# A linear-attention layer on one Trainium2 core: x statistics spread over the projections, norms between products, the next batch's first transpose moved, the first batch ahead of the weights

## The chip, the core and the metric

The kernel is one program on one core of a Trainium2 chip. It has TensorE (PE, matmuls and transposes), VectorE (DVE), ScalarE (ACT), GpSimd (POOL) and SyncE (SP), which here issues the transfers; each runs its own instruction list in order and meets the others through semaphores. Sums and transposes of PE land in eight PSUM banks. The metric is the device time of the whole program in microseconds, lower is better.

## What is computed

Four layers with residuals; x is 8 x 1024 x 256, fp32.

```python
x = x + attn_a(layernorm(x))     # a state space layer
x = x + ffn(layernorm(x))        # experts
x = x + attn_b(layernorm(x))     # linear attention: the layer of the change
x = x + ffn(layernorm(x))

# attn_b, H = 16 heads of 16
q = silu(x @ Wq.T); k = silu(x @ Wk.T); v = silu(x @ Wv.T)
f = log_sigmoid(x @ Wf.T)
k = k / max(norm(k), 1e-12)
def step(S, inp):
    qt, kt, vt, ft = inp
    S = exp(ft) * S + kt[:, None] * vt[None, :]
    return S, qt @ S
gate = sigmoid(x @ Wg1.T @ Wg2.T)
o = layernorm_without_bias(o * gate) * ln_w
return o @ Wo.T
```

## The kernel before

The layers run one after another; the linear attention (`gla_layer`) takes the stretch from 1743.5 to 2669 us of the span. Each layer object `Mem` has a list of semaphores, and `Mem.start` (L77) raises each of the 72 of this layer by one on SP and then holds all engines at a barrier.

The layer goes batch by batch (B = 8), each with 1024 tokens in C = 8 chunks of 128. Function `run` (L1409) gives every engine the same frame: `first()`, which prepares batch 0; `project(0)`; a loop over b in 0 to 5 with `chunks(b)` and `project(b + 1)`; then `chunks(6)`, `project(7)`, `chunks(7)` and `last()`. `project` makes q, k, v and the gate of one batch, chunk by chunk, and finishes the output of the batch before. `chunks` runs the recurrence in chunk form, and in its gaps prepares x of the next batch.

In the first part, `first()`: DVE waits for the ten weight loads (semaphore `s_w`), scales WoT by ln_w (L1964), then takes the statistics of x of batch 0 (`moments`: eight bn_stats at L1976 and seven small operations), ACT makes the root (`root`, L1706 to L1708), DVE `inverse_root` and `norm_x` (L2011), PE transposes the normed tiles (`turn_x`, L1491), ACT copies them out (`turned_x`, L1721), PE makes the narrow product for decay and gate (`narrow`, L1501), and so on to `sum_f` (L1521).

In `project`, for each chunk PE makes two products (qk at L1565, v and gate at L1571 and L1574), ACT takes three tanh (L1793 to L1801), DVE forms q, k (L2075, L2077) and v (L2085), POOL squares k (`square`, L1904). DVE sums the squares over each head in two parts (L2096), after chunk 5 those of chunks 0 to 3, after chunk 7 those of 4 to 7. `moments` of the next batch stands after chunk 6. At the end stands a chain of small operations: `n2h` (L2103, L2104) on DVE, `nl` (L1819) on ACT, `sF` and `dF` (L2111, L2113) on DVE, the k weights on ACT (L1822); then DVE makes `inverse_root` and four `norm_x` of the next batch.

In `chunks`, for each chunk c: PE transposes q and k of chunk c + 1 (L1555), makes the products S (L1639), transposes or narrows something of the next batch, makes `intra(c - 1)` (L1606) and `inter(c - 1)` (L1616), turns back (L1626) and makes U (L1663). ACT makes sixteen exponentials, the decay products Dg (L1843), copies `intra(c - 1)` out (`copy_intra`, L1831), copies q and k (L1774, L1776), then copies out what PE made of the next batch. DVE multiplies S by Dg into Ag, four times (L2145), and does the output of chunk c - 1; in chunks 0 and 1 it norms x tiles 4 to 7. POOL weighs k (L1930), adds the causal mask to the decay rows, four operations a chunk (`mask`, L1894), and moves the state (L1936, L1946).

The order on every engine is the order of the code. A plan of the banks (L1376 to L1407) names who uses a bank in turn; within the chunks everything prepared for the next batch goes through bank 7, one after another: {x0, x1, x2, g0, x3, g1, zf, FT0, FT1}. A producer waits until the reader before it in the same bank has released it: PE at the head of `turn_x`, by ACT's release at the end of `turned_x` (L1724).

```python
early = {0: ["x0"], 1: ["x1"], 2: ["x2"], 3: ["x3"], 4: ["g1"], 5: ["zf"], 6: ["FT0"]}
late = {2: ["g0"], 6: ["FT1"]}
```

## Time and profile before

| | before |
|---|---|
| three runs, median (lowest to highest) | 3383.15 us (3380.73 to 3385.68) |
| the profiled execution | 3383.41 us |
| its span | 3381.6 us |
| the linear attention in it | 1743.5 to 2669 us |

The span runs from the first to the last recorded instruction; 1.8 us of the execution lie around it. Read the profile by stage: a batch is a `project` of about 41 us and `chunks` of about 69 us. A row of the timeline gives the start, the length in microseconds, the engine, line, operation and operands, how often, and in brackets the idle time of the engine ahead of it and what ended that. The granted clock of PE is 1.00 at its full 2.4 GHz.

### The profile page before, as it was taken

Reading aid. Unit: us, or ns where it says so; the run is one execution under the profiler, and the core shown is the slowest. Engines: PE = TensorE matmul, PEld = TensorE weight load, DVE = VectorE, ACT = ScalarE, POOL = GpSimd, SP = SyncE. Lnnn points to the kernel's source line nnn. Section 1 sums busy time; section 2 is a strip of 40 time slices with the busy share of each in tenths; the row PEclk is TensorE's granted clock in tenths of the full one; section 3 lists DMA queues with packets and bytes.
Section 4 is the critical chain, followed back from the end, with each engine's and each line's share of the span. In section 5 each row is a group of like instructions: output and inputs, shape, how many; then the busy total and the mean of one; then the engine's idle time right before and its main releaser. Section 6 shows DMA issues by size and latency. Waiting matters only on the chain. (4 is left out here: it accounts for less than half of the span.)

```text
span 3381.6 us, 48410 instructions
## 1 busy us (share of the span) xinstructions
PE 2812.2 (83%) x16340; PEld 2035.0 (60%) x16340; DVE 1764.0 (52%) x2690; ACT 1729.3 (51%) x3845; POOL 1596.2 (47%) x1408
## 2 busy tenths in 40 slices
PE   4888888888875499999957887888788629999998
PEld 2444444444443388888845555555555418888887
DVE  7999999999995111111016666666666621111110
ACT  4888888888865311111116567655766651111111
POOL 4889988988864311111105455544564360111111
PEclk8999999999996699999978898888888759999999
DMA  4663222222215611123012344234422371321110
GB/s 145 176 178 104 70 69 76 70 69 75 70 63 202 215 72 71 71 72 125 16 52 104 110 128 152 82 96 126 152 82 85 129 248 74 111 88 71 71 71 16
DMA packets 162067, 343.07 MB, mean 101 GB/s; under 512 B 16711, under 2 KB 110346, under 8 KB 153632
## 3 DMA queue, kind: packets, MB, share of 16 engines
q1 hardware_dynamic: 142656, 289.09, 26.0%
q0 software_dynamic: 17920, 50.50, 4.3%
q8 instruction: 144, 2.36, 0.3%
q14 instruction: 99, 0.81, 0.1%
q10 hardware_dynamic: 1248, 0.31, 0.0%
HBM read 228.92 MB, written 115.12 MB: 102 GB/s over the span
## 5 line engine op out<-in xcount | busy, mean ns | idle before, releaser
L611 POOL TENSOR_TENSOR ssm_hh<-ssm_hh,ssm_crep 128x1024 f32<-128x1024 f32 x256 | 605.0, 2366 | 124.1 <-DVE ssm_hh L772 119.3
L772 DVE TENSOR_TENSOR_SCAN ssm_hh<-ssm_Ad,ssm_slot 128x1024 f32<-128x1024 f32 x256 | 584.1, 2282 | 20.6 <-DVE ssm_slot L766 0.5
L349 PE MATMUL ssm_yps<-ssm_hh,ssm_diag 128*128 128x512 f32 x1024 | 503.4, 596 | 12.6 <-POOL ssm_hh L611 12.4
L485 ACT ACTIVATE ssm_vT<-ssm_xn,ssm_BT 128x256 f32<-128x256 f32 x960 | 407.7, 496 | 0.0
L339 PEld LDWEIGHTS ssm_slot<-g_ident,ssm_vT 128*128 128x128 f32 x2048 | 231.2, 142 | 291.9 <-DVE ssm_hh L772 145.5
L339 PE MATMUL ssm_slot<-g_ident,ssm_vT 128*128 128x128 f32 x2048 | 298.5, 280 | 90.7 <-DVE ssm_hh L772 59.5
L475 ACT ACTIVATE ssm_Ad<-ssm_delta,ssm_negA 128x1024 f32<-128x1024 f32 x256 | 293.8, 1148 | 136.7 <-DVE ssm_hh L772 128.5
L1894 POOL TENSOR_TENSOR gla_Fr<-gla_Fr,gla_later 128x512 f32<-128x512 f32 x256 | 320.1, 1282 | 86.4 <-DMA gla_Fr<-gla_frow 86.2
L1158 ACT ACTIVATE f1e_h<-f1e_psH 128x512 f32<-128x512 f32 x160 | 95.5, 597 | 492.2 <-PE f1e_psH L1126 492.2
L1158 ACT ACTIVATE f2e_h<-f2e_psH 128x512 f32<-128x512 f32 x160 | 95.5, 597 | 491.9 <-PE f2e_psH L1126 491.9
L766 DVE SCALAR_TENSOR_TENSOR ssm_slot<-ssm_Ad,ssm_slot 128x1024 f32<-128x1024 f32 x256 | 309.5, 1209 | 25.9 <-PE ssm_slot L339 21.5
L1167 POOL DMA_INDIRECT xmid<-f1e_out,f1e_idx x80 | 78.8, 985 | 510.8 <-DVE f1e_out L1193 486.3
L1167 POOL DMA_INDIRECT out_x<-f2e_out,f2e_idx x80 | 78.8, 985 | 510.2 <-DVE f2e_out L1193 498.0
L1843 ACT ACTIVATE gla_Dg<-gla_Fr,gla_sF 128x128 f32<-128x128 f32 x1024 | 306.1, 387 | 11.1 <-ACT gla_xnT L1721 4.5
L1193 DVE SCALAR_TENSOR_TENSOR f2e_out<-f2e_psO,f2e_rows 128x256 f32<-128x256 f32 x80 | 35.0, 479 | 502.1 <-PE f2e_psO L1137 502.1
L1193 DVE SCALAR_TENSOR_TENSOR f1e_out<-f1e_psO,f1e_rows 128x256 f32<-128x256 f32 x80 | 35.0, 479 | 502.1 <-PE f1e_psO L1137 502.1
L1126 PE MATMUL f1e_psH<-f1e_xT,f1w 128*128 128x256 f32 x1280 | 284.6, 381 | 0.0
L1126 PE MATMUL f2e_psH<-f2e_xT,f2w 128*128 128x256 f32 x1280 | 284.1, 380 | 0.0
L1137 PE MATMUL f1e_psO<-f1w,f1e_h 128*128 128x256 f32 x1280 | 282.6, 379 | 0.0
L1137 PE MATMUL f2e_psO<-f2w,f2e_h 128*128 128x256 f32 x1280 | 282.6, 379 | 0.0
L1137 PEld LDWEIGHTS f1e_psO<-f1w,f1e_h 128*128 128x128 f32 x1280 | 243.2, 190 | 33.0
L1137 PEld LDWEIGHTS f2e_psO<-f2w,f2e_h 128*128 128x128 f32 x1280 | 243.2, 190 | 33.0
(324 smaller groups left out, 4454.1 us busy)
## 6 DMA issues: line engine op xcount, KB each, us to landing
ssm_crep<-ssm_crows SPq DMA_DIRECT2D x128, 512.0 KB, 3.7
gla_Fr<-gla_frow SPq DMA_DIRECT2D x64, 1024.0 KB, 4.6
slots<-g_zero SPq DMA_DIRECT2D x54, 771.0 KB, 10.3
f1e_rows<-slots SPq DMA_DIRECT2D x40, 514.0 KB, 10.1
f2e_rows<-slots SPq DMA_DIRECT2D x40, 514.0 KB, 10.2
f1w<-in_W SPq DMA_DIRECT2D x16, 1024.0 KB, 7.9
f2w<-in_W SPq DMA_DIRECT2D x16, 1024.0 KB, 7.8
g_xres<-in_x SPq DMA_DIRECT2D x8, 1024.0 KB, 11.7
```

What stands on the lines that cost most here:

```text
L339: last = nc.tensor.transpose(slot[t % 2][:, q * P:(q + 1) * P], vT[N % 2][:, q, c * P:(c + 1) * P], g.ident[:, :])
L349: last = nc.tensor.matmul(yps[:, c, h * HALF:(h + 1) * HALF], diag[:, k, :], hh[t % RING][:, h * HALF:(h + 1) * HALF], start=(n == 0), sto ...
L475: a.activation(Ad[t % 3][:, :], delta[b % 2][:, c, :], ACT.Exp, scale=negA[:, c, n:n + 1]).then_inc(s_ad, 1)
L485: ins = a.activation(vT[N % 2][:, q, :], xn[b % 2][:, q, :], ACT.Copy, scale=BT[b % 2][:, q % 2, q // 2, n:n + 1])
L611: p_.tensor_tensor(hh[t % RING][:, :], hh[t % RING][:, :], crep[N % 3][:, :], ALU.mult).then_inc(s_hc, 1)
L766: v.scalar_tensor_tensor(slot[t % 2][:, :], Ad[t % 3][:, :], -1.0, slot[t % 2][:, :], ALU.add, ALU.mult).then_inc(s_u, 1)
L772: v.tensor_tensor_scan(hh[t % RING][:, :], Ad[t % 3][:, :], slot[t % 2][:, :], 0.0, ALU.mult, ALU.add).then_inc(s_h, 1)
L1126: last = nc.tensor.matmul(bank[:, half * BLK:(half + 1) * BLK], w1[e % 2][:, c, f * P:(f + 1) * P], xT[k % 2][:, c, :], start=(c == 0), st ...
L1137: last = nc.tensor.matmul(psO[k % 2][:, j * D:(j + 1) * D], h[k % 2][:, f, j * P:(j + 1) * P], w2[k // NB % 2][:, f, :], start=(f == 0), s ...
L1158: a.activation(h[k % 2][:, 2 * q:2 * q + 2, :], psH[q][:, :].rearrange("p (f t) -> p f t", f=2), ACT.Relu).then_inc(s_h, 1)
L1843: last = a.activation(Dg[r][:, u, :], Fr[c % RF][:, h, :], ACT.Exp, bias=sF[:, c * H + h:c * H + h + 1])
L1894: ins = p_.tensor_tensor(part, part, later[:, :].unsqueeze(1).broadcast_to([P, HG, P]), ALU.add)
```

## The change

1. `Mem.start` deals the 72 increments over SP, ACT, DVE and PE in turn.
2. In `first()`, PE's `turn_x`, ACT's `root` and `turned_x` and DVE's statistics, root and norms of batch 0 stand ahead of the wait for the weights; DVE's work on WoT (`weights`) stands behind `decay(0)`, and PE's wait for it behind `sum_f`.
3. In `project`, DVE takes the statistics of the next x one tile after each of chunks 0 to 4 and three after chunk 5; the seven small operations of `moments` stay after chunk 6. The squares are summed in three parts: chunks 0 to 3 after chunk 5, 4 and 5 after chunk 6, 6 and 7 at the end.
4. The norms of tiles 0 to 3 of the next x move from the end of `project` into chunk 0, one behind each product Ag.
5. x0 of the next batch: PE's `turn_x(0)` moves from behind the S products of chunk 0 to behind U0, ACT's `turned_x(0)` from the end of chunk 0 to behind the sixteen exponentials of chunk 1.

```diff
--- before.py
+++ after.py
@@ -76,8 +76,10 @@
     def start(self):
 
-        for s in self.ordinary:
-            self.nc.sync.sem_inc(s, 1)
+        nc = self.nc
+        engines = (nc.sync, nc.scalar, nc.vector, nc.tensor)
+        for n, s in enumerate(self.ordinary):
+            engines[n % len(engines)].sem_inc(s, 1)
         if self.ordinary:
             self.nc.all_engine_barrier()
@@ -1384,8 +1386,8 @@
-        early = {0: ["x0"], 1: ["x1"], 2: ["x2"], 3: ["x3"], 4: ["g1"], 5: ["zf"], 6: ["FT0"]}
-        late = {2: ["g0"], 6: ["FT1"]}
+        early = {1: ["x1"], 2: ["x2"], 3: ["x3"], 4: ["g1"], 5: ["zf"], 6: ["FT0"]}
+        late = {0: ["x0"], 2: ["g0"], 6: ["FT1"]}
@@ -1641,7 +1643,7 @@
                         if key is not Banks.LAST:
-                            if c < 4:
+                            if 0 < c < 4:
                                 turn_x(b + 1, key, c)
@@ -1664,7 +1666,9 @@
                             last.then_inc(banks.full_sem(key, f"U{c}"), 1)
                         if key is not Banks.LAST:
-                            if c == 2:
+                            if c == 0:
+                                turn_x(b + 1, key, 0)
+                            elif c == 2:
                                 narrow(b + 1, key, 0)
@@ -1674,15 +1678,15 @@
                 def first():
 
-                    pe.wait_ge(s_w, 16 * len(loads) + 1)
-                    pe.wait_ge(s_pre, 2)
                     for jp in range(4):
                         turn_x(0, None, jp)
+                    pe.wait_ge(s_w, 16 * len(loads) + 1)
                     for h in range(2):
                         narrow(0, None, h)
                     turn_z(0, None)
                     for h in range(2):
                         sum_f(0, None, h)
+                    pe.wait_ge(s_pre, 2)
@@ -1843,7 +1847,9 @@
                         if key is not Banks.LAST:
-                            if c == 3:
+                            if c == 1:
+                                turned_x(b + 1, key, 0)
+                            elif c == 3:
                                 narrowed(b + 1, key, 0)
@@ -1852,7 +1858,7 @@
                         if key is not Banks.LAST:
-                            if c < 4:
+                            if 0 < c < 4:
                                 turned_x(b + 1, key, c)
@@ -1865,10 +1871,10 @@
                     a.preload_act_table_set("natural_log_exp_and_others")
-                    a.wait_ge(s_w, 16 * len(loads) + 1)
                     root(0)
                     for jp in range(4):
                         turned_x(0, None, jp)
+                    a.wait_ge(s_w, 16 * len(loads) + 1)
@@ -1957,24 +1963,30 @@
-                v.wait_ge(s_w, 16 * len(loads) + 1)
-                v.memset(v2[:, C * D:], 0.0).then_inc(c0.sem, 1)
-                c0.count()
-                for c in range(DC):
-                    v.tensor_scalar(WoT[:, c, :], WoT[:, c, :], lnw[:, c:c + 1], None, ALU.mult).then_inc(c0.sem, 1)
+
+                def weights():
+                    v.wait_ge(s_w, 16 * len(loads) + 1)
+                    v.memset(v2[:, C * D:], 0.0).then_inc(c0.sem, 1)
                     c0.count()
-                v.wait_ge(s_dv, c0.n + 1)
-                v.sem_inc(s_pre, 1)
-                pre = c0.n
-                PER = 2
+                    for c in range(DC):
+                        v.tensor_scalar(WoT[:, c, :], WoT[:, c, :], lnw[:, c:c + 1], None, ALU.mult).then_inc(c0.sem, 1)
+                        c0.count()
+                    v.wait_ge(s_dv, c0.n + 1)
+                    v.sem_inc(s_pre, 1)
+
+                PER = 3
+
+                def stats_x(b, js):
+                    v.wait_ge(s_xl, b * 16 + 16 + 1)
+                    for j in js:
+                        ins = v.bn_stats(g.st[:, bass.ds(b * TB + j, 1), :], g.xres[:, bass.ds(b * TB + j, 1), :])
+                        if j == C - 1:
+                            ins.then_inc(s_mom, 1)
...
@@ -2064,6 +2076,13 @@
+
+                    def sum_sq(c0, c1):
+                        some = slice(c0 * H, c1 * H)
+                        v.wait_ge(e_sq.sem, e_sq.after(b, c1 - 1))
+                        v.tensor_reduce(n2[:, some], sq[:, some, :], AX.X, ALU.add).then_inc(t_.sem, 1)
+                        t_.count()
+
@@ -2090,13 +2109,15 @@
-                        if c in (5, 7):
-                            some = slice(0, 4 * H) if c == 5 else slice(4 * H, 8 * H)
-                            v.wait_ge(e_sq.sem, e_sq.after(b, 3 if c == 5 else 7))
-                            v.tensor_reduce(n2[:, some], sq[:, some, :], AX.X, ALU.add).then_inc(t_.sem, 1)
-                            t_.count()
-                        if c == 6 and more:
-                            moments(b + 1)
+                        if more and c < 6:
+                            stats_x(b + 1, (c,) if c < 5 else (5, 6, 7))
+                        if c == 5:
+                            sum_sq(0, 4)
+                        elif c == 6:
+                            sum_sq(4, 6)
+                            if more:
+                                moments(b + 1)
+                    sum_sq(6, 8)
                     v.wait_ge(t_.sem, t_.here() + 1)
@@ -2113,7 +2134,6 @@
                     if more:
                         inverse_root(b + 1)
-                        norm_x(b + 1, key, range(4))
@@ -2144,6 +2164,8 @@
                                             ALU.mult).then_inc(banks.free_sem(key, f"S{c}{r}"), 1)
+                            if c == 0 and key is not Banks.LAST:
+                                norm_x(b + 1, key, (r,))
                             if c and r == 2:
@@ -2162,10 +2184,12 @@
                 def first():
 
+                    stats_x(0, range(C))
                     moments(0)
                     inverse_root(0)
                     norm_x(0, None, range(8))
                     decay(0)
+                    weights()
```

ACT, from the end of chunk 0 to `copy_intra(0)` in chunk 1, in the loop over the batches. L1774 and L1776 are the copies of q and k, L1721 is `turned_x`, L1843 the decay products, L1831 `copy_intra`. Before:

```order
L1774 ACTIVATE gla_qT1<-gla_bank4 128x256
L1776 ACTIVATE gla_kT1<-gla_bank4,gla_pair 128x256 x2
...
L1721 ACTIVATE gla_xnT<-gla_bank7 128x2x256
...
L1843 ACTIVATE gla_Dg0<-gla_Fr1,gla_sF 128x128 x4
L1843 ACTIVATE gla_Dg1<-gla_Fr1,gla_sF 128x128 x4
...
L1843 ACTIVATE gla_Dg2<-gla_Fr1,gla_sF 128x128 x4
...
L1843 ACTIVATE gla_Dg3<-gla_Fr1,gla_sF 128x128 x4
...
L1831 ACTIVATE gla_tv<-gla_bank5 128x512
```

and now:

```order
L1778 ACTIVATE gla_qT1<-gla_bank4 128x256
L1780 ACTIVATE gla_kT1<-gla_bank4,gla_pair 128x256 x2
...
L1847 ACTIVATE gla_Dg0<-gla_Fr1,gla_sF 128x128 x4
L1847 ACTIVATE gla_Dg1<-gla_Fr1,gla_sF 128x128 x4
...
L1847 ACTIVATE gla_Dg2<-gla_Fr1,gla_sF 128x128 x4
...
L1847 ACTIVATE gla_Dg3<-gla_Fr1,gla_sF 128x128 x4
...
L1725 ACTIVATE gla_xnT<-gla_bank7 128x2x256
...
L1835 ACTIVATE gla_tv<-gla_bank5 128x512
```

`turned_x(0)`, which fills xnT from bank 7, now stands behind the exponentials and directly ahead of `copy_intra(0)`. The exponentials are shown once for each of the four tiles Dg.

PE in chunk 0, from the last S product to the transposes of q and k for chunk 1; L1491 is `turn_x`, L1663 is U. Before:

```order
L1639 MATMUL gla_bank3<-gla_qT0,gla_kT0 128x128
...
L1491 MATMUL gla_bank7<-g_ident,gla_xn0 128x128 x2
...
L1491 MATMUL gla_bank7<-g_ident,gla_xn1 128x128 x2
...
L1663 MATMUL gla_bank6<-gla_v2,gla_ktil0 128x128 x2
...
L1555 MATMUL gla_bank4<-g_ident,gla_qh 128x128 x2
L1555 MATMUL gla_bank4<-g_ident,gla_kh 128x128 x2
```

and now:

```order
L1641 MATMUL gla_bank3<-gla_qT0,gla_kT0 128x128
...
L1665 MATMUL gla_bank6<-gla_v2,gla_ktil0 128x128 x2
...
L1493 MATMUL gla_bank7<-g_ident,gla_xn0 128x128 x2
...
L1493 MATMUL gla_bank7<-g_ident,gla_xn1 128x128 x2
...
L1557 MATMUL gla_bank4<-g_ident,gla_qh 128x128 x2
L1557 MATMUL gla_bank4<-g_ident,gla_kh 128x128 x2
```

`turn_x(0)` has moved behind U0. `turn_x(1)` is still behind the S products of chunk 1 and ahead of `intra(0)`, in the same bank 7.

DVE from the end of the projections into chunk 0; L2011 is `norm_x`, L2145 the products Ag. Before:

```order
L2011 TENSOR_SCALAR gla_xn0<-g_xres,g_mean,g_rstd 128x256
L2011 TENSOR_SCALAR gla_xn1<-g_xres,g_mean,g_rstd 128x256
L2011 TENSOR_SCALAR gla_xn2<-g_xres,g_mean,g_rstd 128x256
L2011 TENSOR_SCALAR gla_xn3<-g_xres,g_mean,g_rstd 128x256
...
L2145 TENSOR_TENSOR gla_Ag0<-gla_bank0,gla_Dg0 128x512
L2145 TENSOR_TENSOR gla_Ag0<-gla_bank1,gla_Dg1 128x512
L2145 TENSOR_TENSOR gla_Ag0<-gla_bank2,gla_Dg2 128x512
L2145 TENSOR_TENSOR gla_Ag0<-gla_bank3,gla_Dg3 128x512
L2154 TENSOR_TENSOR gla_th1<-gla_bank6,gla_bmask 128x256
```

and now:

```order
L2165 TENSOR_TENSOR gla_Ag0<-gla_bank0,gla_Dg0 128x512
L2023 TENSOR_SCALAR gla_xn0<-g_xres,g_mean,g_rstd 128x256
L2165 TENSOR_TENSOR gla_Ag0<-gla_bank1,gla_Dg1 128x512
L2023 TENSOR_SCALAR gla_xn1<-g_xres,g_mean,g_rstd 128x256
L2165 TENSOR_TENSOR gla_Ag0<-gla_bank2,gla_Dg2 128x512
L2023 TENSOR_SCALAR gla_xn2<-g_xres,g_mean,g_rstd 128x256
L2165 TENSOR_TENSOR gla_Ag0<-gla_bank3,gla_Dg3 128x512
L2023 TENSOR_SCALAR gla_xn3<-g_xres,g_mean,g_rstd 128x256
L2176 TENSOR_TENSOR gla_th1<-gla_bank6,gla_bmask 128x256
```

The four norms now alternate with the four products; the last norm stands ahead of the product with the mask of heads (L2154, now L2176).

## Rows read from the trace of the kernel before

**Rows 1.** Windows by stage: busy of each engine, PE's granted clock (PEclk), DMA share, GB/s.

```profile
core 0: us, PE busy (x) PEld busy (x) DVE busy (x) ACT busy (x) POOL busy (x), PEclk, DMA share, GB/s
1887.70:1928.80 41.10, 37.06 (x151) 23.32 (x154) 28.70 (x79) 17.11 (x41) 12.96 (x15) 0.97 0.06 23
1928.80:1997.70 68.90, 54.20 (x688) 39.84 (x688) 44.11 (x86) 56.29 (x171) 44.08 (x45) 0.85 0.52 159
```

**Rows 2.** Semaphore increments by line: durations in ns, least, median, most; first and last start.

```profile
L80 SPq EVENT_SEMAPHORE  x72: 17/17/17, 1738.7 to 1743.3; - x72
...
L2081 DVEq EVENT_SEMAPHORE  x64: 49/50/50, 1780.9 to 2591.3; - x64
```

**Rows 3.** DMA issue (us to landing last), and timeline of the start, DVE and PE.

```profile
g_xres<-xmid SPq DMA_DIRECT2D x1, 1024.0 KB, 5.4
...
1753.46 0.33 DVE L1964 TENSOR_SCALAR gla_WoT<-gla_WoT,gla_lnw 128x256 f32<-128x256 f32 x1 [26.89 <-issue]
...
1754.20 2.71 DVE L1976 BATCH_NORM_STATS2 g_st<-g_xres 128x6 f32<-128x256 f32 x8
...
1763.49 4.66 PE L1501 MATMUL gla_bank<-gla_xnT,gla_Wgf 128*48 128x512 f32 x8
```

**Rows 4.** Timeline, batch 1, end of the projections, DVE and ACT.

```profile
1920.94 2.71 DVE L1976 BATCH_NORM_STATS2 g_st<-g_xres  x8 [0.47 <-DVE gla_v L2085]
...
1926.48 1.22 DVE L2096 TENSOR_REDUCE gla_n<-gla_Ag 128x64 f32<-128x1024 f32 x1 [0.15 <-POOL gla_Ag L1904]
...
1929.76 3.87 DVE L2011 TENSOR_SCALAR gla_xn<-g_xres,g_mean,g_rstd 128x256 f32 x4
...
1928.09 0.31 ACT L1819 ACTIVATE gla_nl<-gla_n2h 128x128 f32<-128x128 f32 x1 [1.18 <-DVE gla_n2h L2104]
```

**Rows 5.** Timeline, batch 0, end of the projections and chunk 1, DVE and ACT.

```profile
1807.76 1.23 DVE L2103 TENSOR_SCALAR gla_n2h<-gla_n 128x64 f32<-128x64 f32 x1
...
1810.25 0.31 ACT L1819 ACTIVATE gla_nl<-gla_n2h 128x128 f32<-128x128 f32 x1 [2.60 <-DVE gla_n2h L2104]
...
1813.15 4.77 ACT L1843 ACTIVATE gla_Dg<-gla_Fr,gla_sF 128x128 f32<-128x128 f32 x16
...
1829.09 0.60 ACT L1831 ACTIVATE gla_tv<-gla_bank 128x512 f32<-128x512 f32 x1 [2.19 <-PE gla_bank L1606]
```

**Rows 6.** Timeline, batch 1, chunks 0 and 1, ACT, DVE and POOL.

```profile
1929.59 4.78 ACT L1843 ACTIVATE gla_Dg<-gla_Fr,gla_sF 128x128 f32<-128x128 f32 x16
...
1935.57 0.60 ACT L1721 ACTIVATE gla_xnT<-gla_bank 128x512 f32<-128x512 f32 x1 [0.21 <-ACT gla_kT L1776]
1936.36 4.79 ACT L1843 ACTIVATE gla_Dg<-gla_Fr,gla_sF 128x128 f32<-128x128 f32 x16 [0.19 <-ACT gla_xnT L1721]
1941.05 0.57 ACT L1831 ACTIVATE gla_tv<-gla_bank 128x512 f32<-128x512 f32 x1
...
1933.55 2.47 DVE L2145 TENSOR_TENSOR gla_Ag<-gla_bank,gla_Dg 128x512 f32<-128x512 f32 x4
...
1930.89 5.10 POOL L1894 TENSOR_TENSOR gla_Fr<-gla_Fr,gla_later 128x512 f32<-128x512 f32 x4
```

**Rows 7.** Timeline, batch 7, chunks 0 and 1, ACT.

```profile
2596.39 4.76 ACT L1843 ACTIVATE gla_Dg<-gla_Fr,gla_sF 128x128 f32<-128x128 f32 x16
...
2602.34 4.78 ACT L1843 ACTIVATE gla_Dg<-gla_Fr,gla_sF 128x128 f32<-128x128 f32 x16 [0.20 <-ACT gla_kT L1776]
```

**Rows 8.** Chunk 3 of batch 1, chunk 1 of batch 2: timeline and windows, as in rows 1.

```profile
1957.43 0.66 PE L1491 MATMUL gla_bank<-g_ident,gla_xn 128*128 128x128 f32 x4
...
1959.17 0.60 ACT L1831 ACTIVATE gla_tv<-gla_bank 128x512 f32<-128x512 f32 x1 [2.49 <-PE gla_bank L1606]
...
1957.40:1959.20 1.80, 1.80 (x41) 1.40 (x38) 1.67 (x3) 0.03 (x1) 1.80 (x3) 1.00 0.83 328
...
2049.45 1.11 PE L1491 MATMUL gla_bank<-g_ident,gla_xn 128*128 128x128 f32 x4
...
2052.50 0.60 ACT L1831 ACTIVATE gla_tv<-gla_bank 128x512 f32<-128x512 f32 x1 [0.45 <-PE gla_bank L1606]
...
2049.40:2052.50 3.10, 3.10 (x41) 2.23 (x38) 1.98 (x3) 2.65 (x11) 2.38 (x2) 0.53 0.02 5
```

More of the change, by code:

```diff
@@ L1959, in _ @@
                 c0 = Tally(s_dv)
-                v.wait_ge(s_w, 16 * len(loads) + 1)
-                v.memset(v2[:, C * D:], 0.0).then_inc(c0.sem, 1)
-                c0.count()
-                for c in range(DC):
-                    v.tensor_scalar(WoT[:, c, :], WoT[:, c, :], lnw[:, c:c + 1], None, ALU.mult).then_inc(c0.sem, 1)
-                    c0.count()
-                v.wait_ge(s_dv, c0.n + 1)
-                v.sem_inc(s_pre, 1)
-                pre = c0.n
-                PER = 2
+                pre = 1 + DC
+                def weights():
+                    v.wait_ge(s_w, 16 * len(loads) + 1)
+                    v.memset(v2[:, C * D:], 0.0).then_inc(c0.sem, 1)
+                    c0.count()
+                    for c in range(DC):
[10 more added lines that the diff above has]
+                            ins.then_inc(s_mom, 1)
                 def moments(b):
                     n_ = Tally(s_mom, b * 10)
-                    v.wait_ge(s_xl, b * 16 + 16 + 1)
                     st1 = g.st[:, bass.ds(b * TB, TB), :]
-                    for j in range(C):
-                        ins = v.bn_stats(g.st[:, bass.ds(b * TB + j, 1), :], g.xres[:, bass.ds(b * TB + j, 1), :])
-                    ins.then_inc(n_.sem, 1)
                     v.wait_ge(n_.sem, n_.count() + 1)
```

## The prediction

> **What bounds the kernel now.** Read the stages first, then the timelines around the places that the change touches. The two rows of [rows 1] are one batch's projections and its eight chunks. In the projections PE is busy 37.06 of 41.10 us. In the chunks no engine is full, but ACT, with 56.29 of 68.90 us, is the fullest, and its rows follow each other almost without a gap: its instruction order is the clock of a chunk. So a microsecond counts where it moves PE in the projections or ACT in the chunks, and in the stretches between, where one small operation hands over to the next. There are three of these: the start of the linear attention, the tail of a projection, and chunk 1. Times below are from the start of the span. The sum is made against the profiled execution, 3383.41 us; the median is 3383.15, 0.3 us less, so I take no step between them. About 0.2% (6.8 us) is what a measurement can tell from no change.
>
> **1. The increments at the start.** SP gives 72 of them between 1738.7 and 1743.3 us [rows 2], 4.6 us, 64 ns each of which 17 are the instruction. Now each of four engines gives 18. On DVE the same kind takes 50 ns, 33 more, so I estimate 97 ns each there: 18 x 0.097 = 1.8 us. Gain 2.8 us; bounds 3.4 (18 at SP's pace) and 0 (if the barrier behind them waits for something else, such as the layer before).
>
> **2. The first batch before the weights.** x of batch 0 is issued at 1743.57 and lands after 5.4 us, at 1749.0. DVE reads it only at 1754.20, after its work on WoT at 1753.46 [rows 3]. In front of that, everything waits for the ten weight loads. Now the statistics start at the landing: gain 5.2 us. From there to PE's narrow product at 1763.49 nothing needs a weight; it comes to 1758.3, when the weights (landed by 1753.46) are there. The work on WoT goes behind `decay`; it is about 0.6 us on DVE, while PE sums f, and is needed a whole batch later, so it costs nothing; if that cover failed, 0.6. PE's clock is the uncertain part: if it rises at the same absolute time rather than after the same work, up to 1.7 us of the gain (my estimate: half of 3.5 us of transposes) is lost. I take 5.2, range 3.5 to 5.2.
>
> **3. The tail of a projection, batches 1 to 6.** Before, eight statistics (2.71 us at 1920.94) lie ahead of chunk 7's products on DVE; the last reduction comes at 1926.48 and takes 1.22 us, and ACT waits 1.18 us for its result before it takes `nl` at 1928.09 [rows 4]. The statistics go to chunks 0 to 5, where the stage is PE's and each costs 0.34 us (2.71/8); the last reduction is half as long. DVE is then ready some 3 us earlier (2.71 + 0.6), so ACT is bound by itself and starts at 1928.09 - 1.18 = 1926.9. Gain 1.18 a batch, 7.1 for six. What is late next is ACT's own row of copies behind its table load, so the other 2 us of DVE's gain are worth nothing. Lower bound: 0.6 (if the seven small operations, which stay in chunk 6 behind a new wait for POOL's square of chunk 5, hold back q and k of chunk 7). Batch 7 has no next x: 0.
>
> **4. Batch 0.** Here POOL runs eight masks in a row beside DVE's tail, and `n2h`, a small operation, takes 1.23 us [rows 5], as long as a mask; ACT waits 2.60 us for `n2h`. With the 2.71 us out of the way ACT is bound by its own end: gain 2.6. In chunk 1 `copy_intra(0)` runs 1829.09 - 1813.15 = 15.9 us after the first decay product, because Ag0, whose products set free what chunk 1's decay products overwrite, stood behind four norms that met the masks. With the norms between the products that wait goes, and part 5's 14.5 us holds instead: gain 1.4. Together 4.0, range 2 to 5.
>
> **5. x0 later: the new wait.** This is the dear part. x0 and x1 share bank 7. In after, ACT empties x0 only behind chunk 1's sixteen decay products. PE's `turn_x(1)` stands behind the S products of chunk 1 and ahead of `intra(0)`, and it now waits for that. Behind it on PE: `intra(0)`, `inter(0)`, the turning back, U1; and ACT's own `copy_intra(0)`, its next instruction, waits for `intra(0)`. From the first decay product of the batch (0 = 1929.59) before [rows 6]: x0 is taken at 5.98, chunk 1's products start at 6.77, the copy of intra(0) at 11.46, with no wait. After: chunk 1's products start at 5.95, as in batch 7 which has no x0 (2596.39 to 2602.34) [rows 7]. They take 4.79, `turned_x(0)` 0.60, so the bank is free at about 11.4 and PE starts x1 at 11.5. From the start of an x turn to ACT's copy of intra: 1.74 us where the granted clock is 1.00 (1957.43 to 1959.17) [rows 8] and 3.05 where it is 0.53 (2049.45 to 2052.50). In chunk 1 x1 took 1.11 us (the lower level, 1.2 GHz) in all seven batches that have one; x3, the same work, took 0.66 in chunk 3. So the copy comes at 13.2 to 14.5. I take the middle, 13.9, since PE now idles ahead of it, but before the clock rose near there: +2.4 a batch (against 11.46; in two batches the copy was at 12.0, and for these I take 14.5). The loss passes through whole, as ACT makes the pace of the following chunks. Six batches: +14.4; bounds 6 x 1.75 = 10.5 and 6 x 3.05 = 18.3. Batch 0 is in part 4 and batch 7 has none.
>
> **6. Norms between the products, batches 1 to 6.** Before, four norms take 3.87 us (1929.76) ahead of Ag0's four products, 2.47 us [rows 4, 6]. ACT did not wait for Ag0 in these batches, so nothing is gained. The norms run beside the same masks as before, so on part 5's scale all four products are done by about 6.4 + 0.6, S1 ends by 9 at the lower clock, and chunk 1's products on DVE are through before x1 is, at 12.6. Zero, by that cover of 2.5 us between S1 and x1; without it, rival B's price.
> The row gives 0.97 us for a norm beside POOL's masks, of which four take 5.10 us [rows 6]. The Trainium skill ("SBUF — State Buffer", section "Who interferes with whom") has DVE and GpSimd (POOL) share a port pair as an exclusive lock, held for a whole instruction by the one that comes first. The 1.23 us of [rows 5] agree with it. By that rule a norm put after each product may each time find a new mask in the way: the sum would be rival B's 3384.1, where the row's mean gives 3378.7.
>
> **Sum:** -2.8 - 5.2 - 7.1 - 4.0 + 14.4 = -4.7; 3383.4 - 4.7 = **3378.7 us**, 0.14% less: a change that measurement can hardly tell.
>
> **Rivals.**
> A. The new wait costs little. For it: ACT already waits 2.49 us for `intra(2)` in chunk 3 [rows 8]; if what PE does there doesn't hang on ACT, a later ACT only waits less, and what was lost in chunk 1 comes back. Then 3383.4 - 19.1 = 3364.3. Against it: PE's narrow product in chunk 2 needs bank 7 empty, which ACT does at that chunk's end, so PE in chunk 3 moves along with ACT. Chance 0.18, with 3362 to 3371 as its range.
> B. The norms hold back Ag. Each norm after a product meets a mask that has just begun, so a product and a norm take 2.47/4 + 1.27 (5.10/4) = 1.9 us, and the last Ag0 is done 1.2 (a quarter of 4.78) + 4 x 1.9 = 8.8 after the first decay product rather than at 7. S1 at the lower clock (some 2 us, as two x turns) ends at 10.8, four products of 0.62 follow, and `intra(0)` may start at 13.4 rather than behind x1 at 12.6: +0.9 with the hand-over, 3378.7 + 5.4 = 3384.1 [rows 4 to 6]. The lock of the Trainium skill's page (part 6) would do just this. For it: the 1.23 us of [rows 5]; against it: the four masks are over at 1930.89 + 5.10 = 1936.0, 6.4 after the first decay product. Chance 0.12.
> C. The start brings nothing (the barrier and the landing of x are both bound by what was before): 3383.4 - 4.7 + 8.0 = 3386.7. Against it: DVE's first row stands 5.2 us behind the landing. Chance 0.07.
> D, slower. PE's longer idle in chunk 1 keeps its clock at the lower level through chunk 3. Price: 3.05 for the wait, and in chunk 3, where PE already holds ACT (2.49 us), 1.3 for x3 and intra (3.05 - 1.74) and about 0.9 for the S products ahead of them (my estimate, by the 1.74 us that PE's x and intra take at full clock): 5.2 a batch, 31.5 in all: 3383.4 - 19.1 + 31.5 = 3395.8. It decides from 4.3 us a batch on ((19.1 + 6.8)/6). For it: the granted clock of chunk 1 is 0.53 in batch 2. Against it: chunk 3 had 1.00 although ACT, and PE with it, waited before it, too. Chance 0.11.
>
> **Chances and range.** The forecast, 3371 to 3384, has 0.52. The range leaves out D and the lower half of A: 3365 to 3387, some 0.8. Faster by over 0.2% (below 3376.6): A's 0.18 and the part of the forecast where the wait is nearer its lower bound, 0.22: 0.40. Slower (over 3390.2): D, 0.11. Within: 0.49.
>
> **What would show it.** In after's trace: (1) the increments in about 1.8 us; (2) statistics of batch 0 at the landing of x and the narrow product 5 us nearer to the barrier; (3) no wait of ACT before `nl` in batches 1 to 6; (4) batch 0's `copy_intra(0)` at about 14.5 after its first decay product; (5) in chunk 1 of six batches ACT waits about 2 us for `intra(0)`, PE's x1 starting right behind ACT's `turned_x(0)`, and the chunks of a batch are 2.4 us longer than before; (6) the last Ag0 before 8. Wrong it would be if chunks take no longer than before (A), if x1 starts later than ACT's release (B), or if PE's rows of chunk 3 are long (D).

## The result, and the profile after

| | before | after |
|---|---|---|
| median of 19 runs | 3384.71 us | 3378.88 us |
| lowest to highest | 3380.62 to 3387.35 | 3373.97 to 3385.60 |
| span of the profiled execution | 3381.6 us | 3376.1 us |

The ratio is 0.9984, 95% interval 0.9978 to 0.9991: some 5 us less (3 to 7), 0.16%: clear of zero, but inside the 0.2% that was called no change. The forecast was 3378.7 us. Rows below are in the order of the prediction's parts; times are from the start of the span, and the columns are those of the rows of before.

The increments (semaphore events of line 82, which is `Mem.start` now), after:

```profile
L82 SPq EVENT_SEMAPHORE  x18: 17/17/17, 1737.0 to 1738.0; - x18
L82 ACTq EVENT_SEMAPHORE  x18: 17/17/17, 1737.0 to 1738.2; - x18
L82 DVEq EVENT_SEMAPHORE  x18: 21/21/21, 1737.0 to 1738.6; - x18
L82 PEldq EVENT_SEMAPHORE  x18: 51/51/51, 1737.1 to 1739.7; - x18
```

4.6 us [rows 2] have become 2.7. PE is the last: its 18 increments start 0.15 us apart, those of SP 0.06.

The start of the layer, timeline of SP, DVE and PE, after:

```profile
1740.08 0.37 SPq L1455 DMA_DIRECT2D g_xres<-xmid  x1
...
1745.73 2.71 DVE L1983 BATCH_NORM_STATS2 g_st<-g_xres 128x6 f32<-128x256 f32 x8 [20.86 <-DMA g_xres<-xmid]
...
1764.35 0.33 DVE L1973 TENSOR_SCALAR gla_WoT<-gla_WoT,gla_lnw 128x256 f32<-128x256 f32 x1
...
1751.38 3.65 PE L1493 MATMUL gla_bank<-g_ident,gla_xn 128*128 128x128 f32 x16 [27.43 <-DVE gla_xn L2023]
1754.95 4.58 PE L1503 MATMUL gla_bank<-gla_xnT,gla_Wgf 128*48 128x512 f32 x8
```

The statistics now start at the landing of x, and the narrow product comes 1754.95 - 1740.08 = 14.9 us after the issue of x, against 1763.49 - 1743.57 = 19.9 [rows 3].

The tail of the projections of batch 1, timeline of DVE and ACT, after:

```profile
1912.35 0.69 DVE L2083 TENSOR_REDUCE gla_n<-gla_Ag 128x32 f32<-128x512 f32 x1
1913.07 0.22 DVE L2124 TENSOR_SCALAR gla_n2h<-gla_n 128x64 f32<-128x64 f32 x1
...
1914.39 0.21 ACT L1712 ACTIVATE g_mean<-g_mean 128x8 f32<-128x8 f32 x1
1914.50 0.29 ACT L1823 ACTIVATE gla_nl<-gla_n2h 128x128 f32<-128x128 f32 x1
```

The reduction is half as long, and ACT takes `nl` (1914.50) right behind its own root: the 1.18 us of [rows 4] are gone, in all six batches.

Chunk 1 of batch 1, timeline of ACT and PE, and behind it PE's rows at the same place of batch 4:

```profile
1915.99 4.78 ACT L1847 ACTIVATE gla_Dg<-gla_Fr,gla_sF 128x128 f32<-128x128 f32 x16
...
1921.98 4.78 ACT L1847 ACTIVATE gla_Dg<-gla_Fr,gla_sF 128x128 f32<-128x128 f32 x16 [0.22 <-ACT gla_kT L1780]
1926.67 0.57 ACT L1725 ACTIVATE gla_xnT<-gla_bank 128x512 f32<-128x512 f32 x1
1930.46 0.60 ACT L1835 ACTIVATE gla_tv<-gla_bank 128x512 f32<-128x512 f32 x1 [3.21 <-PE gla_bank L1608]
...
1927.41 1.11 PE L1493 MATMUL gla_bank<-g_ident,gla_xn 128*128 128x128 f32 x4 [1.27 <-ACTq L1728]
1928.45 1.94 PE L1608 MATMUL gla_bank<-gla_Ag,gla_v 128*32 128x128 f32 x32
...
2267.09 0.70 PE L1493 MATMUL gla_bank<-g_ident,gla_xn 128*128 128x128 f32 x4 [1.37 <-ACTq L1728]
2267.79 1.08 PE L1608 MATMUL gla_bank<-gla_Ag,gla_v 128*32 128x128 f32 x32
```

and the windows of these two places, with the granted clock third from the end:

```profile
1928.20:1930.90 2.70, 2.70 (x36) 1.97 (x35) 0.00 (x0) 0.44 (x1) 2.70 (x3) 0.50 0.77 313
2267.70:2269.10 1.40, 1.40 (x35) 1.14 (x35) 0.00 (x0) 0.17 (x1) 1.40 (x2) 1.00 0.69 281
```

This is the new wait, with its name: PE stands idle 1.27 us until ACT's release of bank 7 (L1728), turns x1, makes `intra(0)`, and ACT, which has nothing else to do, waits 3.21 us. `copy_intra(0)` comes 14.5 us behind the first decay product, against 11.5 [rows 6]. In batch 4 the clock was at its full level and it came at 13.3. These are the two ends that the prediction gave.

### The profile page after: what moved, and what is told of

It is laid out like the page before. It is cut to its first block and busy times, and to the rows that moved or that the text cites. A ratio compares the mean times of both kernels' runs of the same rounds, so it can differ in the third digit from the quotient of the medians.

```text
span 3376.1 us, 48429 instructions
## 1 busy us (share of the span) xinstructions
PE 2803.3 (83%) x16340; PEld 2029.6 (60%) x16340; DVE 1753.7 (52%) x2698; ACT 1728.2 (51%) x3845; POOL 1597.0 (47%) x1408
## 6 DMA issues: line engine op xcount, KB each, us to landing
g_xres<-in_x SPq DMA_DIRECT2D x8, 1024.0 KB, 11.8
```

## The experiments

Each changes a few lines of one of the two kernels. "Copy 0" is the time from the first decay product of a batch to `copy_intra(0)`; the ratio is to the kernel before, on the same chip.

**1. The changed kernel without part 5** (`x0_early`).

```diff
-        early = {1: ["x1"], 2: ["x2"], 3: ["x3"], 4: ["g1"], 5: ["zf"], 6: ["FT0"]}
-        late = {0: ["x0"], 2: ["g0"], 6: ["FT1"]}
+        early = {0: ["x0"], 1: ["x1"], 2: ["x2"], 3: ["x3"], 4: ["g1"], 5: ["zf"], 6: ["FT0"]}
+        late = {2: ["g0"], 6: ["FT1"]}
...
-                            if 0 < c < 4:
+                            if c < 4:
                                 turn_x(b + 1, key, c)
...
-                            if 0 < c < 4:
+                            if c < 4:
                                 turned_x(b + 1, key, c)
```

The calls for x0 behind U0 and behind chunk 1's exponentials go; these lines are not shown.

> The changed kernel with part 5 undone: x0 of the next batch is turned behind the S products of chunk 0 and taken by ACT at the end of chunk 0, as before; everything else as changed. Theory: the 14.0 us that the chunks of batches 1 to 6 grew by (first decay product to last copy of intra, changed trace against the one of before) are the wait for bank 7. So copy_intra(0) comes again at 11.5 to 12.1 us behind the first decay product, the chunks of these batches take 65 us again, and the time is 14 us below the changed kernel: ratio to before 0.9940 to 0.9950 (about 19 us less). Rival (the norms between the products hold back Ag and so intra): copy_intra(0) stays at 13.3 to 14.5, ratio 0.998. Rival (PE's low clock in chunk 1 is a matter of its own): between the two, 0.996.

3373.7 us, ratio 0.9962 (0.9949 to 0.9976). Taking the wait away gave back only about 7 us of the 14. ACT hardly waits for `intra(0)` any more (0 to 0.24 us), yet copy 0 is at 12.7 to 13.0 in batches 1 to 5, and at 11.4 in batch 6. The timeline of DVE, PE and ACT in batch 1 of this kernel shows a thing that I had not looked for:

```profile
1916.18 2.09 PE L1641 MATMUL gla_bank<-gla_qT,gla_kT 32*128 32x128 f32 x32
...
1917.14 4.78 ACT L1845 ACTIVATE gla_Dg<-gla_Fr,gla_sF 128x128 f32<-128x128 f32 x16
...
1920.68 0.69 DVE L2161 TENSOR_TENSOR gla_Ag<-gla_bank,gla_Dg 128x512 f32<-128x512 f32 x1 [3.39 <-issue]
1921.28 0.97 DVE L2019 TENSOR_SCALAR gla_xn<-g_xres,g_mean,g_rstd 128x256 f32 x1
1922.17 0.68 DVE L2161 TENSOR_TENSOR gla_Ag<-gla_bank,gla_Dg 128x512 f32<-128x512 f32 x1
1922.78 0.76 DVE L2019 TENSOR_SCALAR gla_xn<-g_xres,g_mean,g_rstd 128x256 f32 x1
...
1924.05 0.40 DVE L2019 TENSOR_SCALAR gla_xn<-g_xres,g_mean,g_rstd 128x256 f32 x1
...
1923.59 0.69 PE L1493 MATMUL gla_bank<-g_ident,gla_xn 128*128 128x128 f32 x2 [0.59 <-DVE gla_xn L2019]
...
1924.31 0.60 ACT L1723 ACTIVATE gla_xnT<-gla_bank 128x512 f32<-128x512 f32 x1 [1.40 <-PE gla_bank L1493]
```

DVE idles 3.39 us ahead of the first product Ag. What that product reads is there long before: the four decay products 1.3 us after ACT began, and PE's products S (L1641) end at 1918.3. The profile puts the idle time down to "issue" in batches 1 to 3, and in 4 and 5 to ACT's decay product, which had ended some 2 us earlier there too. The norms follow late, x0 follows them, and ACT waits 1.40 to 1.42 us to take x0 in batches 1 to 5, and 0.14 in batch 6. The first product comes 3.2 to 3.6 us behind the first decay product in batches 1 to 5 and 1.3 behind it in batches 6 and 7. What differs is the code between: at the end of the projections of batches 1 to 5 the loop jumps back (L1415 here, L1413 in the kernel before), in batch 6 it falls through, and the chunks of batch 7 stand outside it. New theory: DVE's first instruction behind the jump comes 3.3 us late, and the four norms in front of it used to cover that.

The rows of the loop's own line show it directly (durations in ns: least, median, most; then first and last start). DVE in this kernel, at the jump ahead of batch 1 and where it falls through ahead of batch 6:

```profile
L1415 DVEq COMPARE_BRANCH  x1: 62/62/62, 1917.4 to 1917.4; - x1
L1415 DVEq FUSED_REGOPS  x1: 63/63/63, 1920.5 to 1920.5; - x1
...
L1415 DVEq COMPARE_BRANCH  x1: 55/55/55, 2475.7 to 2475.7; - x1
```

and DVE in the kernel before, at the jump ahead of batch 1:

```profile
L1413 DVEq COMPARE_BRANCH  x1: 63/63/63, 1929.9 to 1929.9; - x1
L1413 DVEq FUSED_REGOPS  x1: 62/62/62, 1932.8 to 1932.8; - x1
```

The branch takes 0.06 us, and the next instruction of DVE's list, a register operation at the jump's target, comes 3.1 us behind it. Nothing of DVE's is recorded between the two. The kernel before has the same jump, 2.9 us, but there the four norms run from 1929.76 to 1933.63 [rows 4] and lie over the whole of it. From branch to register operation it is 2.75 to 3.08 us at every jump of this loop, in the kernel before, the changed one and all eleven experiments.

**2. Part 5 alone** (`x0_late_only`): the kernel before with the lines of experiment 1 the other way round.

> The kernel before with part 5 alone: x0 is turned behind U0 and taken by ACT behind chunk 1's sixteen exponentials. Theory: copy_intra(0) moves from 11.5 to 14.5 in batches 1 to 6, 3.0 us each where the clock is at its lower level, and some more in batch 0; 14 to 19 us in all, ratio 1.0042 to 1.0055. Rival (norms): no wait of ACT in chunk 1, ratio 1.000.

3405.4 us, ratio 1.0058 (1.0044 to 1.0072), a little above the range expected. Copy 0 is at 14.4 to 14.5 in all of batches 1 to 6, with ACT's waits of 3.1 to 3.2 us, and the chunks of these six batches are 19.4 us longer than before in the trace. So the wait for bank 7 needs nothing else from the change. In the changed kernel it stands over the jump's delay, and at copy 0 the two don't add: 14.5 with and without the late norms.

The 19.4 are 5.4 more than the chunks of the changed kernel grew by. Of these, 1.2 are its batch 4 with copy 0 at 13.3; the rest is there by chunk 3, where ACT waits 2.6 to 3.0 us for `intra(2)` in batches 1 to 5, against 1.9. PE's granted clock, taken from 28 to 32 us behind the first decay product, is 0.69 to 0.82 there, against 0.92 to 1.00 in the changed kernel. Batch 1 in this kernel and in the changed one:

```profile
1958.68:1962.68 4.00, 4.00 (x57) 2.97 (x60) 0.94 (x2) 2.12 (x7) 4.00 (x4) 0.71 0.35 100
...
1943.99:1947.99 4.00, 3.78 (x74) 2.98 (x73) 1.89 (x3) 2.13 (x7) 4.00 (x4) 0.92 0.29 117
```

That is what rival D described, in this experiment and not in the changed kernel. Why the clock differs between the two is open.

**3. PE's half of part 5** (`x0_late_pe`): the changed kernel, but ACT takes x0 at the end of chunk 0.

```diff
-                            if c == 1:
-                                turned_x(b + 1, key, 0)
-                            elif c == 3:
+                            if c == 3:
...
-                            if 0 < c < 4:
+                            if c < 4:
                                 turned_x(b + 1, key, c)
```

> The changed kernel with PE's turn of x0 behind U0 as changed, but ACT takes it at the end of chunk 0 as before: which half of part 5 costs. Theory: only ACT's half, since U0 and x0 are through some 5 us before ACT gets there; so the time and chunk 1 are those of the kernel with x0 wholly early, ratio 0.9940 to 0.9950. Rival (PE's half holds back the turning of q and k for chunk 1, or DVE's next norms): ACT waits ahead of turned_x(0) or ahead of its copies, 1 us or more a batch, ratio 0.996 or more.

3369.95 us, ratio 0.9957 (0.9943 to 0.9970), within the interval of experiment 1 and with much the same copy 0, 12.7, in batches 1 to 5. ACT waits 1.4 us to take x0 there, which the rival had as its sign, but it does so in experiment 1, too, where PE's half is undone. It is ACT's half of part 5 that makes the wait; the rest of the shortfall is not PE's half but what experiment 1 showed.

**4. The wait with nobody behind it** (`x1_behind_intra`): the changed kernel, but PE turns x1 behind `inter(0)`.

```diff
-                            if 0 < c < 4:
+                            if 0 < c < 4 and c not in (1,):
                                 turn_x(b + 1, key, c)
...
                             inter(c - 1)
+                            if key is not Banks.LAST and c in (1,):
+                                turn_x(b + 1, key, c)
```

> The changed kernel with part 5 kept, but PE turns x1 in chunk 1 behind inter(0) instead of ahead of intra(0): the wait for bank 7 stays, only nobody that ACT needs stands behind it. Theory: the price lay in the order on PE, so copy_intra(0) comes at about 11.5 with little or no wait, and the time is within 3 us of the kernel with x0 early: ratio 0.9940 to 0.9955. Rival: the late release itself costs (DVE's norms 6 and 7 and ACT's turned_x(1) come late, ACT then waits for x1 at the end of chunk 1): the 2 to 3 us a batch come back there, ratio 0.998.

3360.4 us, ratio 0.9924 (0.9910 to 0.9937), some 13 us below the kernel with x0 early, where at most 3 were expected. Copy 0 in batches 1 and 2, timeline of ACT:

```profile
1913.85 4.78 ACT L1849 ACTIVATE gla_Dg<-gla_Fr,gla_sF 128x128 f32<-128x128 f32 x16
...
1925.75 0.60 ACT L1837 ACTIVATE gla_tv<-gla_bank 128x512 f32<-128x512 f32 x1 [0.65 <-PE gla_bank L1608]
...
2025.26 4.78 ACT L1849 ACTIVATE gla_Dg<-gla_Fr,gla_sF 128x128 f32<-128x128 f32 x16
...
2037.35 0.60 ACT L1837 ACTIVATE gla_tv<-gla_bank 128x512 f32<-128x512 f32 x1 [0.85 <-PE gla_bank L1608]
```

One call moved on PE wins 20 us over the changed kernel by the ratios. The bank is released as late as before; the price was in the place of `turn_x(1)` on PE. That it is faster than experiment 1, too, fits x0 taken late: there ACT waits 1.4 us in each of batches 1 to 5 for an x0 that the jump delays, here for none, and copy 0 comes at 11.9 to 12.1 instead of 12.7 to 13.0. The two kernels differ in the place of x1 as well, and no run has x0 early with x1 behind `inter(0)` and the norms between the products; but with at most 0.24 us of wait for `intra(0)` in experiment 1, the place of x1 had little to give there at copy 0.

**5. Parts 1 to 3 alone** (`start_and_tail`): the changed kernel with part 5 undone as in experiment 1, and the norms back at the end of the projections.

```diff
                         inverse_root(b + 1)
+                        norm_x(b + 1, key, range(4))
...
-                            if c == 0 and key is not Banks.LAST:
-                                norm_x(b + 1, key, (r,))
```

> Parts 1 to 3 of the change without parts 4 and 5: the norms stand at the end of the projections and x0 is turned and taken early, as before. New theory, from the kernel with x0 early: there DVE idled 3.4 us before the first product of chunk 0 in batches 1 to 5, where the loop jumps back, and only to 1.3 us behind the first decay product in batches 6 and 7, where it doesn't; the four norms used to hide the jump. So here the first product comes at 4.0 again behind the norms, copy_intra(0) at 11.5 to 12.0 in batches 1 to 6, and the time is about 6 us below the kernel with x0 early: ratio 0.9940 to 0.9950. Rival (the norms between the products cost by POOL's masks and not by the jump): the same gain here, but then the next run shows no late first product in the batches of the loop. Rival (x0_early's smaller gain was something in the tail): copy_intra(0) stays at 12.8.

3361.8 us, ratio 0.9935 (0.9923 to 0.9947). Copy 0 is at 11.8 to 12.0, and the first product at 4.0 behind norms that fill the time. Parts 1 to 3 are worth 18 to 26 us; the prediction's terms for them, without batch 0's chunk, are 2.8 + 5.2 + 7.1 + 2.6 = 17.7. Part of the excess is chance in this one trace: the projections of batches 1 to 6 take 257.6 us together, 10.7 less than before, and none is over 43.4, where the kernel before has two of 45.8 and 45.9.

**6. Part 4 alone** (`norms_only`): the two edits of experiment 5 the other way round, on the kernel before.

> The kernel before with part 4 alone: the norms between the products of chunk 0. Theory of the jump: first product at 3.3 to 3.5 us behind the first decay product in batches 1 to 5 with DVE idle in front of it, at 1.3 in batches 6 and 7; copy_intra(0) at 12.7 to 13.0 in batches 1 to 5, against 11.5 to 12.0, and sooner in batch 0 (14 against 15.9). Sum 5 x 1.3 - 1.9 = +4.6, ratio 1.000 to 1.002. The prediction's part 6: no cost in batches 1 to 6, ratio 0.9995. The masks' rival: the same late copies in batch 6 as in the others.

3387.0 us, ratio 1.0004 (0.9996 to 1.0013): no difference in time, but the trace separates gain from loss. Batches 2 and 6, timeline of ACT and DVE:

```profile
2041.08 4.78 ACT L1843 ACTIVATE gla_Dg<-gla_Fr,gla_sF 128x128 f32<-128x128 f32 x16
2044.59 0.69 DVE L2144 TENSOR_TENSOR gla_Ag<-gla_bank,gla_Dg 128x512 f32<-128x512 f32 x1 [3.36 <-issue]
2053.75 0.57 ACT L1831 ACTIVATE gla_tv<-gla_bank 128x512 f32<-128x512 f32 x1
...
2491.68 4.77 ACT L1843 ACTIVATE gla_Dg<-gla_Fr,gla_sF 128x128 f32<-128x128 f32 x16
2492.97 0.69 DVE L2144 TENSOR_TENSOR gla_Ag<-gla_bank,gla_Dg 128x512 f32<-128x512 f32 x1 [0.97 <-ACT gla_Dg L1843]
2503.03 0.57 ACT L1831 ACTIVATE gla_tv<-gla_bank 128x512 f32<-128x512 f32 x1
```

Copy 0 at 12.7 to 13.4 in the five batches behind a jump, at 11.35 in batch 6 (12.06 before), and 2.7 us sooner in batch 0 (13.3 against 15.9). POOL's masks are not what delays the five: in batch 6 they run beside all four norms (0.94, 0.76, 0.76 and 0.76 us), in batch 2 beside two (1.01 and 0.76, then 0.40 twice), and copy 0 is sooner in batch 6. Its 0.7 us don't last, however: at the copy of `intra(2)` batch 6 stands where it stood before, 29.4 us behind its first decay product.

**7. Parts 1 and 2 alone** (`start_only`): the kernel before with the dealt increments and the first batch ahead of the weights.

```diff
-                v.wait_ge(s_w, 16 * len(loads) + 1)
-                v.memset(v2[:, C * D:], 0.0).then_inc(c0.sem, 1)
...
                     decay(0)
+                    weights()
```

> The kernel before with parts 1 and 2: the increments on four engines, the first batch ahead of the weights. Prediction's parts 1 and 2: 2.8 + 5.2 = 8.0 us, ratio 0.9976; with the 0.15 us that the changed trace shows for an increment on PE (2.7 us for its 18), 1.9 + 5.2 = 7.1, ratio 0.9979. Rival (the start is bound by the landing of the weights or the layer before): ratio 1.000, with PE's narrow product no nearer to the issue of x than 19.9 us.

3380.4 us, ratio 0.9986 (0.9977 to 0.9995), 2 to 8 us less, which holds the 7.1 and just misses the 8.0. The narrow product comes 14.9 us after the issue of x, as in the changed kernel.

**8. x2 and x3 as well** (`x123_late_release`): experiment 4 with `c not in (1, 2, 3)` and `c in (1, 2, 3)`.

> The kernel with x1 behind inter(0), and x2 and x3 moved likewise behind inter(1) and inter(2) on PE. Theory (on PE the turning of x must not stand ahead of intra, which ACT waits for): ACT's wait before copy_intra(2), 1.9 us in all of batches 0 to 6, falls by the 0.66 us that x3 takes, 4.6 us in all; ratio 0.991. Rival: x3 then comes late for ACT's turned_x(3) at the end of the same chunk and the 0.66 comes back there, ratio as with x1 alone, 0.9924.

3361.2 us, ratio 0.9926 (0.9913 to 0.9939), in time the same as x1 alone, as the rival said. ACT's wait ahead of `copy_intra(2)` fell from 1.9 to between 0.2 and 1.0 us in all seven batches. In the trace that copy is 1.1 us sooner on average over the seven, the end of the chunks 0.7: the rest came back at the very end, where ACT waits 2.9 to 3.8 us for `intra(7)`, where it waited 2.4 to 3.7. The timing doesn't show the 0.7 either (5 us in all, within both intervals). Why these waits vary between batches I did not settle.

**9. Three norms ahead of the jump** (`three_norms_ahead`), on experiment 8's kernel.

```diff
                         inverse_root(b + 1)
+                        norm_x(b + 1, key, range(3))
...
-                            if c == 0 and key is not Banks.LAST:
-                                norm_x(b + 1, key, (r,))
+                            if c == 0 and r == 0 and key is not Banks.LAST:
+                                norm_x(b + 1, key, (3,))
```

> The kernel with x1, x2, x3 behind inter, x0 late, and norms 0 to 2 again ahead of the loop's jump on DVE, norm 3 behind the first product. It tells how the 3.3 us at the jump behave. If the jump is served while DVE still works (theory), three norms of 0.97 us cost nothing in batches 1 to 5: the first product stays at 3.3 us behind the first decay product, and comes at about 3.1 in batch 6, which has no jump. If the jump's time is added to the work (rival), the first product comes at 6.2 in batches 1 to 5. Time by the theory: norms out of the way of the products in five batches, copy_intra(0) at 11.3 to 11.5 instead of 11.9 to 12.1, -2.5 us; batch 0, whose norms meet POOL's masks, loses 1 to 2: ratio 0.992, as its parent within the interval.

3353.2 us, ratio 0.9906 (0.9892 to 0.9920), the fastest of all. Batches 2 and 6, timeline of DVE (first decay products at 2024.27 and 2455.92):

```profile
2024.45 2.59 DVE L2025 TENSOR_SCALAR gla_xn<-g_xres,g_mean,g_rstd 128x256 f32 x3
2027.56 0.69 DVE L2168 TENSOR_TENSOR gla_Ag<-gla_bank,gla_Dg 128x512 f32<-128x512 f32 x1 [0.51 <-issue]
...
2456.28 2.59 DVE L2025 TENSOR_SCALAR gla_xn<-g_xres,g_mean,g_rstd 128x256 f32 x3
2458.79 0.68 DVE L2168 TENSOR_TENSOR gla_Ag<-gla_bank,gla_Dg 128x512 f32<-128x512 f32 x1
```

2.6 us of norms are queued in front of the jump, and the first product still comes 3.3 us behind the first decay product: the idle time has shrunk to 0.5 us, from 3.2 in batch 2 of experiment 8. In batch 6, without a jump, there is none. The jump is served while DVE works; its time is not added: the branch of batch 2 starts at 2024.5, beside the first norm, and the register operation at the target comes at 2027.3, after the same 2.8 us as ever.

**10 and 11. All four norms at the end of the projections**, with x1 to x3 behind `inter`, once with x0 early (`norms_at_end_x_behind`), once with x0 late (`norms_at_end_x0_late`).

> Parts 1 to 3 of the change only, and x1, x2 and x3 turned behind inter on PE: norms and x0 as before. Theory: to the kernel with parts 1 to 3 (0.9935) comes the 0.3 us of wait in chunk 1 and 0.9 in chunk 3 for each of batches 1 to 6, and 0.9 in batch 0: 8 us, ratio 0.991. Rival (what chunk 3 gives comes back at the end of the chunks, where ACT waits 2.8 to 3.7 us for intra(7) on PE): 0.9935.

> The same with x0 late as changed (turned behind U0, taken behind chunk 1's exponentials), norms at the end. Theory: with nobody behind the wait for bank 7 whom ACT needs, x0 late costs nothing any more: copy_intra(0) at 11.4 to 11.6 as with x0 early, ratio within 0.001 of that kernel. Rival (the late release still costs, since x1 is turned late and the turning back of chunk 0 stands behind it): 2 us a batch more, ratio 0.995.

3359.3 us, ratio 0.9920 (0.9908 to 0.9933), and 3358.4 us, 0.9913 (0.9900 to 0.9926). Copy 0 is at 11.3 to 11.5 in batches 1 to 6 of both: once `turn_x(1)` stands behind `inter(0)`, it makes no difference whether x0 is taken early or late. To experiment 5, number 10 adds x1 to x3 behind `inter`; 8 us less were expected, 5 came out, and the two intervals overlap. The intervals of experiments 4, 8, 9, 10 and 11 touch each other, so that 9 is ahead of 10 and 11 is likely, not certain.

## Why the prediction came out as it did

The time (3378.7 forecast, 3378.9 measured) and the likeliest case held, and so did the mechanism of most terms. That the time was met to 0.2 us is luck: two misses in part 5 cancelled, part 3's sum moves by 2 us with each of the long projections, and what part 6 left out was covered by part 5.

| part | predicted | the two traces | read from |
|---|---|---|---|
| 1 increments | -2.8 | -1.9 | first to last start, 4.6 and 2.7 us |
| 2 start ahead of the weights | -5.2 | -5.0 | issue of x to the narrow product |
| 3 tail, batches 1 to 6 | -7.1 | -6.6 | last copy of intra to `nl`, 268.3 and 261.7 us in all |
| 4 batch 0 | -4.0 | -5.2 | narrow product to the last copy of intra |
| 5 and 6 chunks of batches 1 to 6 | +14.4 | +14.0 | first decay product to last copy of intra |
| batch 7 | 0 | +0.1 | projections +0.7, chunks -0.6 |
| sum | -4.7 | -4.7, unrounded | |

The spans differ by 5.5 us, of which the layers before and after make up the rest.

Part 1 was mis-sized: PE's increments take 0.15 us, not the 0.097 taken from DVE, so the four engines were done after 2.7 us, not 1.8. Part 2 held, with no visible loss by the clock. Part 3 held by its mechanism in each of the six batches. Its sum is less sure than it looks: the projections took 42.7 to 43.4 us in four of them and 44.7 to 44.9 in two, and before they were spread in the same way. Part 4 held, a little small, since both its gains were there.

Part 5 held by mechanism and place: PE waits for ACT's release, x1 and `intra(0)` follow, ACT waits. Of the two ends given, 13.2 and 14.5, the traces show both, 13.3 once and 14.4 to 14.5 five times. I had taken 13.9 for four batches. (By its own terms the sum would be 4 x 2.44 + 2 x 2.5 = 14.8; the 14.4 takes 2.4 for all six.) The six copies came 15.6 us later together, more than forecast. "The loss passes through whole" did not hold: chunk 3 gave 2.3 us back (its wait, 1.8 to 2.7 us before, is 1.8 to 1.9 after), and 0.7 were added at the end of the chunks. The two misses cancel, and 14.0 is left.

Part 6 is where the mechanism was incomplete. Its zero held, and by the cover that it named: the wait for bank 7 runs to 14.5 whatever DVE does before (experiment 2 has the same 14.5 with the norms in their old place). What it had wrong is what lay under the cover. It counted the norms as work in the way of the products, at worst held up by masks; they were also what hid the loop's jump, and x0, which ACT waits for, hangs on them. The last product of chunk 0 ended 7.9 us behind the first decay product in batches 1 to 5, not at 7 (6.4 before). Alone, part 4 of the change costs 1.2 us on average at copy 0 in each of five batches, and 1.5 at the end of their chunks (experiment 6), where "nothing is gained" and nothing lost was forecast; it pays in batch 0. The same miss stands behind rival A's price: with the wait gone, the rest of the change would give 3364.3, the prediction said. That is about what parts 1 to 3 give (experiment 5), but not the change without its wait, 3373.7 (experiment 1).

Of the rivals: A (the wait comes to little) was wrong, as the wait was there in each batch; of its mechanism, chunk 3 giving back what chunk 1 lost, a seventh was there, 2.3 of 15.6 us. B had the right engine and the wrong cause. The norms beside POOL's masks took 0.97 and 0.76 us in experiment 1, and 0.40 once the masks were over. The Trainium skill's exclusive lock between DVE and GpSimd ("SBUF — State Buffer", section "Who interferes with whom") agrees with norms that wait for POOL. A whole mask of 1.27 us for each, as B priced it, no norm paid. C was wrong by experiment 7. D (the low clock reaches into chunk 3) was wrong for the change: PE's granted clock was down to 0.50 in chunk 1, but x3 in chunk 3 took 0.66 us as before, and `copy_intra(2)` waited 1.90 us in batch 1, less than before [rows 8]. Only experiment 2 shows something of it.

## What to carry to other kernels

When a producer waits for a buffer, look at what is queued behind it on its own engine, not only at who reads the buffer: the same late release cost 14 us with one transpose in the wrong place and nothing with it two steps later (experiments 10 and 11). Work that an engine has queued ahead of a loop's jump can be a cover; before moving it behind the jump, look at the branch and at the first instruction behind it on that engine, and compare the batches that jump with one that doesn't. And when two delays end at the same point, undoing one of them shows the other, not the gain.

## What the runs showed of the hardware

On DVE, 2.75 to 3.08 us passed from the start of the loop's branch to the first instruction at its target, in all thirteen traces at each of the five jumps. Where DVE had nothing queued, its idle time there was 3.1 to 3.4 us (batches 1 to 5 in experiments 1, 3, 4, 6 and 8); with 2.6 us of queued work it was 0.5 to 0.7 (experiment 9), and with four norms there was none. In batch 6 of the same traces, behind the branch that falls through, DVE idled 0.97 us, until the decay product that it needs was there. The same distance for the same loop was 0.26 to 0.31 us on ACT and on POOL, and 3.4 to 4.0 on PE, before and after the change alike. What DVE and PE do in that time was not tested, nor why ACT and POOL need so little.

An increment of a semaphore that waits for nothing took 0.06 us from start to start on SP and 0.15 on PE. PE's x1 and `intra(0)` took 1.11 and 1.94 us at a granted clock of 0.50, and 0.70 and 1.08 at 1.00, at the same place of different batches.
